# Attention masks: three of five single off-diagonal banks through ScalarE and GpSimd, with two buffers for the copy of scores

### Which function is being tuned?

```python
scores = jnp.einsum('bhsd,bhtd->bhst', q, k) / math.sqrt(float(DH))
mask = jnp.tril(jnp.ones((S, S), dtype=scores.dtype))
scores = scores * mask
scores = jnp.where(scores == 0.0, -jnp.inf, scores)
attn = jax.nn.softmax(scores, axis=-1)
out = jnp.einsum('bhst,bhtd->bhsd', attn, v)
```

### What does the change do?

A running credit decides which single bank is shared: each single adds 3, a shared one costs 5, the credit is capped at 7. Singles on the diagonal add credit but are not shared. The copy of scores gets two buffers in turn, so ScalarE waits for the mask before the last one and not for the last. The arena behind it moves up by one bank.

```diff
--- before.py
+++ after.py
@@ -128,7 +128,7 @@
     m.sums_in, m.inverses_out, m.inverses_in = ([ctx.enter_context(nc.semaphore(f"{name}{i}")) for i in range(2)]
                                                 for name in ("sums_in", "inverses_out", "inverses_in"))
     m.o_copied, m.inverted, m.weighed_out = (ctx.enter_context(nc.semaphore(name)) for name in ("o_copied", "inverted", "weighed_out"))
-    a = Carver(m.arena, HG * T + BT + PROB_BANKS * BT)
+    a = Carver(m.arena, HG * T + 2 * BT + PROB_BANKS * BT)
     m.o_raw = a.take(O_RAWS, BT)
     m.spread_inverses = a.take(2, BT)
     m.sums = a.take(2, DH)
@@ -917,7 +917,7 @@
 
 
         jobs = [job for group in self.groups for job in group.jobs]
-        n = at = taken = singles = 0
+        n = at = taken = due = 0
         opened = False
         while taken < len(jobs):
             left = len(jobs) - taken
@@ -930,8 +930,9 @@
                     taken += len(self.units[-1].jobs)
                 at += 2
             else:
-                shared = singles % 2 == 1 and jobs[taken].group.kind == "full"
-                singles = 0 if shared else 1
+                due = min(due + 3, 7)
+                shared = due >= 5 and jobs[taken].group.kind == "full"
+                due -= 5 if shared else 0
                 self.units.append(Unit(n, at, "shared" if shared else "single", jobs[taken:taken + 1]))
                 taken += 1
                 at += 1
@@ -2330,7 +2331,7 @@
 
         a = Carver(m.arena, HG * T)
         q_stack = m.q_stack
-        s_copy = a.take(BT)
+        s_copy = a.take(2, BT)
         probs = a.take(PROB_BANKS, BT)
 
         ps = pb("ps", [P, SCORE_BANKS + 1, BT])
@@ -2488,9 +2489,9 @@
                         act.activation(probs[:, unit.slot:unit.slot + n], ps_s[:, unit.bank:unit.bank + n], ACT.Exp,
                                        scale=1.0 / DH ** 0.5).then_inc(exped, 1)
                     if unit.kind == "shared":
-                        if unit.shares:
-                            act.wait_ge(last_masked, unit.shares)
-                        act.activation(s_copy, ps_s[:, unit.bank], ACT.Copy).then_inc(scores_out, 1)
+                        if unit.shares >= 2:
+                            act.wait_ge(last_masked, unit.shares - 1)
+                        act.activation(s_copy[:, unit.shares % 2], ps_s[:, unit.bank], ACT.Copy).then_inc(scores_out, 1)
                     for b in plan.copied_after[unit.n]:
                         copy_out(b)
                 open_norm(m, act)
@@ -2527,10 +2528,11 @@
                     if unit.kind == "shared":
                         pool.wait_ge(scores_out, unit.shares + 1)
                         pool.wait_ge(exped, unit.scored + 1)
-                        pool.tensor_scalar(s_copy, s_copy, 0.0, 0.0, ALU.is_equal, ALU.is_equal).then_inc(kept, 1)
+                        s = s_copy[:, unit.shares % 2]
+                        pool.tensor_scalar(s, s, 0.0, 0.0, ALU.is_equal, ALU.is_equal).then_inc(kept, 1)
                         pool.wait_ge(kept, unit.shares + 1)
                         p = probs[:, unit.slot]
-                        pool.tensor_tensor(p, p, s_copy, ALU.mult).then_inc(last_masked, 1)
+                        pool.tensor_tensor(p, p, s, ALU.mult).then_inc(last_masked, 1)
                         if unit.shares % 4 == 3 and unit.shares < 20:
                             widen_gates(m, pool, unit.shares // 4, widened)
                     if unit is plan.scaled:
```

### Where does the old version spend its time?

The page is one execution under the profiler, slowest core; times in us unless marked ns, Lnnn a source line. Parts: engine busy times, 40 slices in busy tenths (PEclk is TensorE's granted clock), DMA queues, the critical chain, the costliest instruction groups (busy, mean ns, idle before and its releaser), DMA issues. The chain is left out here.

```text
span 2087.6 us, 30169 instructions
## 1 busy us (share of the span) xinstructions
PE 1922.7 (92%) x10235; PEld 801.0 (38%) x10235; DVE 1705.8 (82%) x2498; ACT 1430.8 (69%) x1962; POOL 1020.7 (49%) x875
## 2 busy tenths in 40 slices
PE   7889999989999989999899999889999978999997
PEld 4442221222222222222222211456666545777775
DVE  6769999999999999999999999757898874443443
ACT  5669999999999999999999999545544531112111
POOL 4764654445444344544454444344674562433434
PEclk9999999999999999999999999999999988999999
DMA  6653221225312043312022010210100114544541
GB/s 214 199 179 62 54 58 33 52 46 114 56 41 52 22 101 66 69 42 51 22 74 78 29 39 32 56 40 21 51 31 11 51 34 142 123 110 100 125 108 25
DMA packets 117917, 146.82 MB, mean 70 GB/s; under 512 B 26233, under 2 KB 97746, under 8 KB 117072
## 3 DMA queue, kind: packets, MB, share of 16 engines
q1 hardware_dynamic: 103184, 130.97, 23.2%
q0 software_dynamic: 14592, 14.08, 3.8%
HBM read 105.24 MB, written 55.08 MB: 77 GB/s over the span
## 5 line engine op out<-in xcount | busy, mean ns | idle before, releaser
L2511 DVE SCALAR_TENSOR_TENSOR arena<-ps,arena 128x1024 f32<-128x1024 f32 (+1 forms) x1072 | 1138.7, 1130 | 40.5 <-ACT arena L2488 32.0
L2488 ACT ACTIVATE arena<-ps 128x1024 f32<-128x1024 f32 (+1 forms) x1207 | 1039.1, 929 | 86.1 <-PE ps L2436 75.5
L2436 PE MATMUL ps<-arena 128*128 128x512 bf16 (+3 forms) x2304 | 605.1, 366 | 83.9 <-DVE arena L2511 66.7
L2452 PE MATMUL ps<-arena,values 128*32 128x512 f32 (+3 forms) x4608 | 565.7, 568 | 2.9 <-ACT arena L2477 2.5
L2530 POOL TENSOR_SCALAR arena<-arena 128x512 f32<-128x512 f32 x135 | 259.5, 1922 | 427.7 <-ACT arena L2493 427.7
L2436 PEld LDWEIGHTS ps<-arena 128*128 128x128 bf16 x2304 | 154.2, 97 | 703.9 <-DVE arena L2511 533.3
L2272 POOL DMA_INDIRECT out<-values,slot_ids x80 | 124.1, 1552 | 213.3 <-DVE values L2138 187.1
L1836 ACT ACTIVATE arena<-ps 128x320 f32<-128x320 f32 x64 | 28.0, 438 | 227.5 <-PE ps L1658 227.5
L2452 PEld LDWEIGHTS ps<-arena,values 128*32 128x32 f32 x4608 | 94.1, 108 | 231.4 <-issue 184.9
L2533 POOL TENSOR_TENSOR arena<-arena 128x512 f32<-128x512 f32 x135 | 172.8, 1280 | 11.2
L2550 POOL TENSOR_SCALAR_AFFINE_SELECT arena<-arena 128x512 f32<-128x512 f32 (+2 forms) x142 | 80.4, 592 | 164.0 <-DVE arena L2511 163.9
(11 more groups left out here) (212 smaller groups left out, 1881.2 us busy)
## 6 DMA issues: line engine op xcount, KB each, us to landing
arena<-parts_dram SPq DMA_DIRECT2D x320, 64.0 KB, 2.3
parts_dram<-arena SPq DMA_DIRECT2D x32, 384.0 KB, 3.0
arena<-parts_dram SPq DMA_DIRECT2D x24, 512.0 KB, 7.6
arena<-in_gate_and_up SPq DMA_DIRECT2D x16, 704.0 KB, 4.2
slots_in_dram<-in_empty_slots SPq DMA_DIRECT2D x20, 520.0 KB, 4.2
arena<-slots_in_dram SPq DMA_DIRECT2D x16, 650.0 KB, 4.9
arena<-inverses_dram SPq DMA_DIRECT2D x32, 256.0 KB
attn_dram<-arena SPq DMA_DIRECT2D x32, 256.0 KB, 2.2
```

The costliest lines, as they stand in the source:

```text
L2436: last = pe.matmul(ps_s[:, unit.bank + i, p.at:p.at + p.width], m.k_stack[:, group.g % 2 * HG + p.head, p.kt * P:p.kt * P + P], q_stack[:, ...
L2452: last = pe.matmul(ps_o[32 * p.head:32 * p.head + 32, p.w0:p.w0 + p.width], m.values_flat[:, at:at + 32], probs[:, job.at % PROB_BANKS, p. ...
L2488: act.activation(probs[:, unit.slot:unit.slot + n], ps_s[:, unit.bank:unit.bank + n], ACT.Exp, scale=1.0 / DH ** 0.5).then_inc(exped, 1)
L2511: dve.scalar_tensor_tensor(p, ps_s[:, unit.bank:unit.bank + n], 0.0, p, ALU.not_equal, ALU.mult).then_inc(bank, 1)
```

### How fast was the old version?

| | before |
|---|---|
| median of three runs | 2085.54 us (2085.16 to 2089.19) |
| profiled execution, its own time | 2089.36 us |
| span of its profile | 2087.6 us |
| TensorE (PE) busy | 1922.7 us, 92% |
| VectorE (DVE) busy | 1705.8 us, 82% |
| ScalarE (ACT) busy | 1430.8 us, 69% |
| GpSimd (POOL) busy | 1020.7 us, 49% |
| mean granted TensorE clock | 0.983 of full speed |

### Did it help?

New time over old: 1.0037, so close to no change.

The kernel after takes 2096.02 us (median of seven runs, 2092.5 to 2096.6); the kernel before took 2087.4 us in seven runs beside it (2085.16 to 2091.8). The ratio is 1.0037, 95% interval 1.0025 to 1.0048: slower by some 8 us where 12 us less were forecast.

The account below looks back on a forecast made before the run. The prediction took a ring of VectorE, ScalarE and TensorE, VectorE fullest, to bound attention. Of 21 us off VectorE, 12 us were to reach the end: 2085.5 - 12 = 2073.5 us, between 2062 and 2086.

Parts of the forecast that it names:

- VectorE sets the pace.: Between 150 and 1350 us, VectorE was taken as the fullest engine, its masking busy 1134.7 of 1200 us and waiting 36.6 us.
- a little over half: Share of the 21 us taken off VectorE that was expected to reach the end of the kernel: 12 us.
- The count of banks.: Shared off-diagonal single banks were to rise from 135 to 168, 33 more, with 154 to 181 thought possible.
- 0.64 us off VectorE per bank, 21 us.: Each of 33 moved banks takes one half-size mask off VectorE, about 0.64 us in a dense row: 21 us.
- 0.48 us on ScalarE per bank, 16 us, out of 80.8 us of waiting.: Each of 33 moved banks adds one copy to ScalarE, 0.48 us: 16 us, set against 80.8 us its exponentials waited.
- GpSimd, with 3.2 us of work per shared bank, fits.: GpSimd's 3.2 us per bank fits between shared singles some 3.8 us apart; the second buffer keeps ScalarE from waiting.
- the expected rise: TensorE's weighing, which had waited only 0.4 us for GpSimd, was to wait somewhat more; no size given.
- The way to the other side.: Rival: ScalarE, its waits for TensorE unavoidable, is the real pacer; 33 copies add 16 us, giving 2101 us; slower 0.13.

### Why was the prediction wrong?

The main cause: a shared bank lengthens ScalarE's work by a copy that holds it about 0.48 us, and in the turn of seven banks that follows a shared single (the time from the end of its exponential to the end of the next single's) ScalarE is already the engine that sets the time: it idled 0.10 of 3.97 us there before the change. With every fourth copy of the changed kernel cut to 64 of 512 columns, which gives ScalarE back what the 31 added copies took, the kernel took 1.0007 (0.9995 to 1.0019) of the time before instead of 1.0037 (1.0025 to 1.0048). What the change takes off VectorE is worth next to nothing: with 30 masks cut from 512 to 64 columns and nothing else changed, the kernel before took 0.9994 (0.9984 to 1.0004) of its time.

Step by step:

- **"VectorE sets the pace."** This is the step that failed. VectorE was indeed the busiest, 291.52 of 300 us against 278.59 of ScalarE and 278.55 of TensorE, but busiest is not the same as pacing when the engines differ by 4% and pass seven banks around. In the turn of seven banks that follows a shared single VectorE already waited 0.26 us before the change, against 0.01 us in the other turns; with 31 masks fewer its masks were busy 15.5 us less and idle 24.6 us more. So the 12 us that were to reach the end, "a little over half" of 21 us of relief, should have been about 1 us, by the 30 shortened masks. The Trainium skill, in "Perfetto Trace Analysis", section "Identifying the Most-Contended Engine", calls the engine of the highest occupancy the most-contended one, to be optimized first. Here the measurement decides otherwise: a relief of 11.4 us of that engine's busy time gave 1 us. What holds the turns that were relieved, in which neither VectorE nor ScalarE ran without a gap, stays open.
- **The count of banks.** 168 shared banks were estimated, a value picked between 154 and 181; 166 were made.
- **0.64 us off VectorE per bank, 21 us.** Mis-sized: its masks' busy time fell by 15.5 us, 0.50 us per bank. Their durations added up fell by 20.5 us (1068 x 1131 ns to 1037 x 1145 ns), but 5.0 us less of them overlap. This mattered little, as none of it reached the end.
- **0.48 us on ScalarE per bank, 16 us, out of 80.8 us of waiting.** The 0.48 us are right (0.47 to 0.48 us in the trace after), which makes 15 us for 31 banks. That the waiting could take it was wrong: ScalarE waited 0.36 us per turn that begins with a single of VectorE and 0.10 us per turn that begins with a shared one. A copy of 0.48 us makes the first kind into the second, so only 0.26 us of waiting give way to it, and the rest lengthens the turn. Turns behind a shared single were longer by 0.15 us before the change too (3.967 against 3.817 us). With 30 copies added and VectorE left its masks, the kernel took 1.0017 (1.0007 to 1.0026), 0.12 us per copy, and in its profile the turns that got a copy grew from 3.786 to 3.962 us. In the changed kernel the same amount of copying made up the step from 1.0007 to 1.0037, some 6 us; whether it is really dearer there, the intervals don't tell.
- **GpSimd, with 3.2 us of work per shared bank, fits.** Its instructions kept their 1922 and 1280 ns, and the second buffer alone changed nothing (0.9999, interval 0.9989 to 1.0008). But it isn't free: with its two instructions cut to 64 columns the changed kernel went from 1.0037 to 1.0029, with intervals that overlap, and a kernel with nearly as many moved banks at other places from 1.0031 to 1.0015. Of the 3.7 per mille of the change itself that would make 0.8 GpSimd's, but the intervals allow none as well, and the 224 turns between off-diagonal singles, where the loss lies, took 879.8 us with its whole work and 879.7 with the cut: its share stays open and is small. TensorE's weighing waited 1.7 us for GpSimd's masks, 0.4 before, so the expected rise came and is small too.
- **The way to the other side.** The prediction's rival, that ScalarE is the real pacer and 33 copies add 16 us, named the mechanism that was measured, as far as the turns behind shared singles go, and slower was given too small a chance, 0.13. Its 16 us counted every copy in full; 8 us came, since ScalarE takes part of each copy out of its waits (0.36 us of waiting in a turn without a copy, 0.10 us in one with it). With all 256 off-diagonal singles shared, 121 more than before, the kernel took 1.0076 (1.006 to 1.0093), 0.13 us for each.

How the time was lost in the mixed case, where both kinds of turn became a little longer (3.5 of the 7.1 us by which the 224 turns grew), was counted from the trace and not tried by itself. Relief and copies, each measured by itself (-0.6 and +1.7 per mille), add up to 1.1 of the change's 3.7 per mille; the intervals are wide, and how the two act together is not shown.

### What carries over to other kernels?

Where several engines pass a few buffers around and all are over 90% busy, the busiest of them is not yet the one to relieve: look, turn by turn, which engine runs without a gap, and how much waiting one turn has for the added work. A sum of idle time over a stage does not say that: here ScalarE's 80.8 us of waiting did not hide 15 us of copies, as 0.48 us of copy met 0.36 us of waiting in a turn, of which 0.10 us stayed. Before work is moved, the two halves can be tried apart (the relief alone, the load alone): relief worth nothing and load that costs tell against the move.

### What did the runs show of the hardware?

A record's length is not what an instruction costs in a row: ScalarE's copy of 128x512 from PSUM is recorded with 603 ns and the next instruction starts 0.47 to 0.48 us after it. The Trainium skill, in "Perfetto Trace Analysis", section "Optimizing Scalar/DVE Operations", says of the fixed data-access overhead of an instruction that "the write-acknowledgement half overlaps with the next instruction"; the trace agrees in kind, with 0.12 to 0.13 us of a record of 0.60 us overlapped here.

GpSimd's added work on SBUF, 31 x (1922 + 1280) ns, left VectorE's instructions as they were: a mask of one bank took 678 ns before and 679 after.

GpSimd's compare of 128x512 took 1922 ns and that of 128x64 took 428 ns, its multiply 1280 and 322 ns: for the compare that is 3.3 ns per column, (1922 - 428) / 448, and for the multiply 2.1 ns, (1280 - 322) / 448.
